# Inputs of an LSTM kept in contiguous tiles per pass and step, in an 8-core kernel of four graph layers

## The diff under test

Each step's input gets a tile of its own per pass, contiguous in the order in which the products read it: `even`, `in3`, `in4` in f32 for first steps, `odd_hi`/`odd_lo`, `in3_hi`/`in3_lo`, `in4_hi`/`in4_lo` for the others. At the end of passes 1 to 3 VectorE writes, where a node goes into the next pass's input, narrower products straight into these tiles, and keeps the whole state in `odd`, `h_p2`, `h_p3`. Nodes that a pass doesn't change are copied over by ScalarE (`relay_after`, ten copies behind the last tanh of a round), and VectorE derives their lo parts. `st_full` is filled by ScalarE in pass 4, and its last columns by VectorE at the end. No input product of passes 2 to 4 reads a strided view any more. Counts and sizes of matmuls stay.

```diff
...
+        W2, W3, W4 = N // 2, N // 3, N // 4
+        def laid(name, parts, nw, dt=F32):
+            return sb(name, [D, parts, OWN * nw], dt, side="right")
+        even, odd, h_p2, h_p3 = laid("even", 1, W2), laid("odd", 1, W2), laid("h_p2", 1, W2), laid("h_p3", 1, W3)
+        odd_hi, odd_lo = laid("odd_hi", 1, W2, F32R), laid("odd_lo", 1, W2, F32R)
+        in3, in4 = laid("in3", 1, W3), laid("in4", 1, W4)
+        in3_hi, in3_lo = laid("in3_hi", 2, W3, F32R), laid("in3_lo", 2, W3, F32R)
+        in4_hi, in4_lo = laid("in4_hi", 3, W4, F32R), laid("in4_lo", 3, W4, F32R)
+        def some(tile, part, nw, first, step, count, batches=slice(0, OWN)):
+            by_window = tile[:, part, :].rearrange("p (b w) -> p b w", w=nw)
+            return by_window[:, batches, first:first + (count - 1) * step + 1:step]
...
+            def full_input(self):
+                return self.of_windows({2: even, 3: in3, 4: in4}[self.p], 0)
+            def split_input(self):
+                if self.p == 1:
+                    return self.nodes(st_hi), self.nodes(st_lo)
+                hi, lo = {2: (odd_hi, odd_lo), 3: (in3_hi, in3_lo), 4: (in4_hi, in4_lo)}[self.p]
+                return self.of_windows(hi, self.t - 1), self.of_windows(lo, self.t - 1)
...
                         need(pe, h_full, st.needs)
+                        if st.p == 3:
+                            need(pe, relaid, 1)
                     elif st.needs:
-                        need(pe, h_lo, st.splits)
+                        need(pe, h_lo, LOS_BEFORE[st.p, st.t, st.a])
+                        if st.p == 3:
+                            need(pe, relaid_lo, st.t)
                     for gate in st.gates:
                         if st.n >= 2:
                         out = st.flat(st.banks[gate])
                         if st.first and st.needs:
-                            mm = pe.matmul(out, weights(st, lstm_w[:, 0], gate), st.nodes(st_full),
+                            mm = pe.matmul(out, weights(st, lstm_w[:, 0], gate), st.full_input(),
                                            start=True, stop=True)
                         else:
-                            hi, lo = st.nodes(st_hi), st.nodes(st_lo)
+                            hi, lo = st.split_input()
                             pe.matmul(out, weights(st, wih_hi, gate), hi, start=True, stop=False)
                             pe.matmul(out, weights(st, wih_lo, gate), hi, start=False, stop=False)
                             mm = pe.matmul(out, weights(st, wih_hi, gate), lo, start=False, stop=st.first)
...
+                def relay(out, src):
+                    act.copy(out, src).then_inc(relaid, 1)
+                def relay_after(p, t):
+                    if (p, t) == (2, 0):
+                        act.wait_ge(h_full, 2)
+                        relay(some(in3, 0, W3, 0, 2, W3 // 2), some(even, 0, W2, 0, 3, W3 // 2))
+                        relay(some(in3_hi, 0, W3, 1, 2, W3 // 2), some(even, 0, W2, 2, 3, W3 // 2))
+                        relay(some(in3_hi, 1, W3, 0, 2, W3 // 2), some(even, 0, W2, 1, 3, W3 // 2))
+                    elif (p, t) == (3, 0):
+                        relay(some(in4, 0, W4, 0, 1, W4), some(even, 0, W2, 0, 2, W4))
+                        relay(some(in4_hi, 1, W4, 0, 1, W4), some(even, 0, W2, 1, 2, W4))
+                    elif (p, t) == (3, 1):
+                        act.wait_ge(h_kept, 4)
+                        relay(some(in4_hi, 0, W4, 0, 1, W4), some(h_p2, 0, W2, 0, 2, W4))
+                        relay(some(in4_hi, 2, W4, 0, 1, W4), some(h_p2, 0, W2, 1, 2, W4))
+                    elif (p, t) == (4, 0):
+                        nodes = st_full[:].rearrange("p (b n) -> p b n", n=N)
+                        relay(nodes[:, :, 0:N:2], some(even, 0, W2, 0, 1, W2))
+                        act.wait_ge(relaid, RELAID - 1)
+                        act.copy(nodes[:, :, 1:N:2], some(h_p2, 0, W2, 0, 1, W2)).then_inc(relaid, 1)
+                    elif (p, t) == (4, 1):
+                        nodes = st_full[:].rearrange("p (b n) -> p b n", n=N)
+                        act.wait_ge(h_kept, 5)
+                        act.wait_ge(relaid, RELAID)
+                        act.copy(nodes[:, :, 2:N:3], some(h_p3, 0, W3, 0, 1, W3)).then_inc(relaid, 1)
...
                 def state_of(st):
-                    a, c = st.a, slice(0, st.cols)
+                    a = st.a
                     o, tanh = st.flat(act_o[a]), st.flat(h_new[a])
-                    full = st.nodes(st_full) if st.last else tanh
                     need(dve, tanh_done, st.n + 1)
-                    dve.tensor_tensor(full, o, tanh, ALU.mult).then_inc(h_full, 1)
-                    if st.split:
-                        hi = st.nodes(st_hi)
-                        dve.tensor_tensor(hi, o, tanh, ALU.mult).then_inc(h_hi, 1)
-                        need(dve, h_hi, st.index_of_split + 1)
-                        dve.tensor_tensor(st.nodes(st_lo), full, hi.bitcast(F32), ALU.subtract).then_inc(h_lo, 1)
+                    if not st.last:
+                        dve.tensor_tensor(tanh, o, tanh, ALU.mult).then_inc(h_full, 1)
+                        return
+                    if st.p == STEPS:
+                        need(dve, relaid, RELAID + 1)
+                        dve.tensor_tensor(st.nodes(st_full), o, tanh, ALU.mult).then_inc(h_full, 1)
+                        return
+                    def product(out, first, step, count, done):
+                        at = slice(first, first + (count - 1) * step + 1, step)
+                        dve.tensor_tensor(out, o[:, :, at], tanh[:, :, at], ALU.mult).then_inc(done, 1)
+                    if st.p == 1:
+                        product(st.of_half(even), 0, 2, W2, h_full)
+                        product(st.of_half(odd), 1, 2, W2, h_kept)
+                        product(st.of_half(odd_hi), 1, 2, W2, h_hi)
+                        parts = [(odd_hi, odd_lo, 0, W2, 0, 1, odd, 0, 1, W2)]
+                    elif st.p == 2:
+                        third = W3 // 2
+                        product(some(in3, 0, W3, 1, 2, third, st.own), 1, 3, third, h_full)
+                        product(some(h_p2, 0, W2, 0, 1, W2, st.own), 0, 1, W2, h_kept)
+                        product(some(in3_hi, 0, W3, 0, 2, third, st.own), 0, 3, third, h_hi)
+                        product(some(in3_hi, 1, W3, 1, 2, third, st.own), 2, 3, third, h_hi)
+                        parts = [(in3_hi, in3_lo, 0, W3, 0, 2, h_p2, 0, 3, third),
+                                 (in3_hi, in3_lo, 1, W3, 1, 2, h_p2, 2, 3, third)]
+                    else:
+                        need(dve, relaid, RELAID - 2)
+                        product(some(in4, 0, W4, 2, 3, 10), 2, 4, 10, h_full)
+                        product(some(h_p3, 0, W3, 0, 1, W3), 0, 1, W3, h_kept)
+                        product(some(in4_hi, 0, W4, 1, 3, 11), 1, 4, 11, h_hi)
+                        product(some(in4_hi, 1, W4, 0, 3, 11), 0, 4, 11, h_hi)
+                        product(some(in4_hi, 2, W4, 2, 3, 10), 3, 4, 10, h_hi)
+                        parts = [(in4_hi, in4_lo, 0, W4, 1, 3, h_p3, 1, 4, 11),
+                                 (in4_hi, in4_lo, 1, W4, 0, 3, h_p3, 0, 4, 11),
+                                 (in4_hi, in4_lo, 2, W4, 2, 3, h_p3, 3, 4, 10)]
+                    kept[0] += 1
+                    need(dve, h_kept, kept[0])
+                    for hi, lo, part, nw, first, step, full, src, src_step, count in parts:
+                        his[0] += 1
+                        need(dve, h_hi, his[0])
+                        own = st.own
+                        dve.tensor_tensor(some(lo, part, nw, first, step, count, own),
+                                          some(full, 0, st.kept_windows, src, src_step, count, own),
+                                          some(hi, part, nw, first, step, count, own).bitcast(F32),
+                                          ALU.subtract).then_inc(h_lo, 1)
+                def relay_low(needed, lo, hi, part, nw, first, step, src, src_first, src_step, count):
+                    need(dve, relaid, needed)
+                    dve.tensor_tensor(some(lo, part, nw, first, step, count), some(src, 0, W2, src_first, src_step, count),
+                                      some(hi, part, nw, first, step, count).bitcast(F32), ALU.subtract) \
+                       .then_inc(relaid_lo, 1)
+                def relay_after(p, t):
+                    if (p, t) == (2, 0):
+                        relay_low(2, in3_lo, in3_hi, 0, W3, 1, 2, even, 2, 3, W3 // 2)
+                        relay_low(3, in3_lo, in3_hi, 1, W3, 0, 2, even, 1, 3, W3 // 2)
+                    elif (p, t) == (3, 0):
+                        relay_low(5, in4_lo, in4_hi, 1, W4, 0, 1, even, 1, 2, W4)
+                    elif (p, t) == (3, 1):
+                        relay_low(6, in4_lo, in4_hi, 0, W4, 0, 1, h_p2, 0, 2, W4)
```

(41 more changed lines are left out.)

## What the kernel has to compute

```python
for p in range(1, MAX_SKIP + 1):          # 1 to 4
    nw = Tv // p                          # Tv = 128 nodes
    wins = h[:, :nw * p, :].reshape(Bv * nw, p, Hd)
    last = _lstm_last(Wih[p - 1], Whh[p - 1], bih[p - 1], bhh[p - 1], wins)
    idx = jnp.arange(nw) * p + (p - 1)
    h = h.at[:, idx, :].set(last.reshape(Bv, nw, Hd))

def step(carry, x_t):                     # of _lstm_last, from zero states
    h, c = carry
    g = x_t @ Wih.T + h @ Whh.T + bias
    i, f, gg, o = jnp.split(g, 4, axis=-1)
    c = jax.nn.sigmoid(f) * c + jax.nn.sigmoid(i) * jnp.tanh(gg)
    h = jax.nn.sigmoid(o) * jnp.tanh(c)
```

## Baseline

| | |
|---|---|
| time, median of 3 | 417.16 us (416.98 to 418.3) |
| profiled execution | 417.61 us, its span 415.9 us (slowest core) |
| LSTM, first product after pass 1's to last state | 349.3 to 406.9 us of the span |
| end of the span | layer norm and store, 406.9 to 415.9 us |
| granted TensorE clock, 349 to 406.9 us | 1.00 |
| weight load of an input product (lines 1516 to 1518), mean, beside the matmuls | 202 to 205 ns |

### One profiled run, no edit

How to read it: one execution, slowest core, us unless ns; L and a number is a source line. 1 busy time by engine, 2 the same in 40 slices (tenths; PEclk the granted TensorE clock), 3 DMA queues, 4 the chain that set the end, 5 groups by cost and what they waited for, 6 DMA issues and landing times. The chain is left out here.

```text
span 415.9 us, 10200 instructions; the slowest of 8 cores (411.0 to 415.9 us)
## 1 busy us (share of the span) xinstructions
PE 375.6 (90%) x3261; PEld 314.6 (76%) x3267; DVE 273.6 (66%) x1321; ACT 311.8 (75%) x753; POOL 231.1 (56%) x350
## 2 busy tenths in 40 slices
PE   5888699999999999999999999877799789799992
PEld 2467588999999999999999999776344266656681
DVE  4547667878878878878878888525555662642445
ACT  3369688999999999999999999528598334633450
POOL 4545677998898889889889876852000120000002
PEclk8689699999999999999999999969999999999998
DMA  3784644563463464464454350000500000000001
GB/s 87 160 203 107 144 101 125 135 151 84 124 153 82 124 155 97 114 148 103 112 147 103 84 122 2 0 2 1 202 2 0 1 2 0 0 2 0 0 2 50
DMA packets 38279, 33.59 MB, mean 81 GB/s; under 512 B 4177, under 2 KB 29650, under 8 KB 38098
## 3 DMA queue, kind: packets, MB, share of 16 engines
q1 hardware_dynamic: 38226, 32.94, 31.9%
HBM read 11.43 MB, written 0.52 MB: 29 GB/s over the span
## 5 line engine op out<-in xcount | busy, mean ns | idle before, releaser
L721 ACT ACTIVATE work_a<-work_a 128x128 f32<-128x128 f32 x256 | 88.4, 504 | 2.2 <-DVE work_a L911 2.2
L911 DVE CUSTOM_DVE_ANT_0 work_a<-bank,mask 128x128 f32<-128x128 f32 x256 | 58.8, 286 | 34.3 <-PE bank L508 19.0
L499 PE MATMUL bank<-w_l,work_a 128*128 128x128 f32 x384 | 56.0, 284 | 3.1 <-ACT work_a L682 3.1
L499 PEld LDWEIGHTS bank<-w_l,work_a 128*128 128x128 f32 x384 | 50.4, 195 | 5.1 <-ACT work_a L682 3.8
L567 PE MATMUL bank<-k_head,q_pairs 128*128 128x256 f32 x256 | 44.7, 297 | 4.2 <-issue 2.8
L676 ACT ACTIVATE probs_hi<-bank 128x512 f16<-128x512 f32 x64 | 44.7, 698 | 5.0 <-PE bank L508 5.0
L847 DVE SCALAR_TENSOR_TENSOR probs_lo<-bank,probs_hi 128x512 f16<-128x512 f32 x64 | 43.2, 675 | 7.0 <-ACT probs_hi L676 7.0
L682 ACT COPY work_a<-bank 128x384 f32<-128x384 f32 x64 | 37.2, 583 | 11.5 <-PE bank L472 11.4
L508 PE MATMUL bank<-ident,work_a 128*128 128x128 f32 x256 | 39.2, 276 | 5.4 <-ACT work_a L721 3.3
L567 PEld LDWEIGHTS bank<-k_head,q_pairs 128*128 128x128 f32 x256 | 37.4, 193 | 8.3 <-issue 5.8
L520 PEld LDWEIGHTS bank<-v_parts,probs_hi 128*128 128x128 f16 x768 | 38.4, 97 | 2.6 <-DVE probs_lo L847 1.3
(11 more groups left out here) (175 smaller groups left out, 1020.1 us busy)
## 6 DMA issues: line engine op xcount, KB each, us to landing
q_pairs<-q_parts SPq DMA_DIRECT2D x64, 128.0 KB, 2.3
k_head<-k_parts SPq DMA_DIRECT2D x64, 128.0 KB, 2.5
work_a<-in_xt SPq DMA_DIRECT2D x16, 256.0 KB, 3.3
k_head<-k_parts SPq DMA_DIRECT2D x64, 64.0 KB, 2.1
work_a<-in_x SPq DMA_DIRECT2D x16, 256.0 KB, 3.3
lstm_w<-in_lstm_w SPq DMA_DIRECT2D x1, 2048.0 KB, 7.6
out<-fin SPq DMA_DIRECT2D x2, 256.0 KB, 2.0
wqkv<-in_wqkv SPq DMA_DIRECT2D x1, 192.0 KB, 3.1
```

Source lines behind the costliest of these rows:

```text
L499: mm = pe.matmul(z_bank(y)[:, b * D:(b + 1) * D], agg3[:, b % 2, k * N:(k + 1) * N], w_l1[:, k, :], start=(k == 0), stop=(k == 2))
L721: e = act.activation(scores[:, b % 2, cols], scores[:, b % 2, cols], ACT.Exp, bias=neg_max[:, b % 2, h:h + 1], scale=-1.0)
L911: op = dve.tensor_tensor_reduce(scores[:, b % 2, cols], (S0, S1)[b % 2][:, cols], mask[:], -1.0, 3.0e38, ALU.add, ALU.min, neg_max[:, b % ...
```

## Expected

The prediction took TensorE to bound the kernel where the change acts, then the recurrence. Savings of 3.3 + 5 + 1.9 + 0.5 - 0.5, about 10 us, gave 407.0 us, range 403.5 to 411.0.

## Timing with the edit

The kernel now needs 2.4% less time.

With the change the kernel took 407.75 us (median of four; 407.36 to 409.4) against 417.27 (median of four; 416.98 to 418.3). The ratio is 0.9757, 95% interval 0.9727 to 0.9787: 2.4% faster, and inside the range forecast.

What follows compares the result with a forecast made beforehand.

Steps and rivals of the forecast that it cites:

- The price of a contiguous product: LSTM's 84 strided products: to fall to 0.12 to 0.16 us, as four contiguous ones elsewhere took 0.12 us each.
- The strongest way to be slower: Weight loads hold contiguous products at 0.2 us, and all copies, some 5 us, lie on the recurrence: 420 us; slower 0.03.
- First steps: First steps of passes 3 and 4: to fall towards 1.3 to 1.7 us, from 2.95 us in pass 4.
- The recurrence: With input products out of the way, it bounds a step of pass 4 at about 3.8 us, before about 4.5.
- The parts listed for the 3.8: Pass 4 step: one hidden gate 0.43 us, three activations of 0.47 and one tanh, three VectorE operations of 0.43.
- Pass 3: LSTM pass 3: about 5 us saved.
- Pass 2: LSTM pass 2: about 2.5 us saved from 24 products, less 0.6 for VectorE's longer list at the end.
- ScalarE's copies: Ten copies, mostly falling where ScalarE waits for the hidden product; 0.5 us lost for those that don't.
- Pass 4: LSTM pass 4: 0.7 us saved per step, about 3.3 us in the pass with its first step.
- Ends of passes: Ends of passes 1 to 3: 0.5 us saved from narrower first products.

## Looking back

### Why the prediction was right, and where its terms were off

**The main cause is the stride of TensorE's moving operand.** The forecast was that the kernel gets about 10 us faster, to 407.0 us, because contiguous input products are cheaper and TensorE bounded the LSTM. It took 407.75 us. With the contiguous tiles kept, but their elements spread 2, 3 and 4 words apart as the old kernel read them, and every product, copy and wait left in place, 10.3 of the LSTM's 11.2 us came back (45.78 to 56.04 us; 56.96 before). The split fp32r products alone brought back 7.8 us, the f32 products of the first steps in passes 3 and 4 alone 2.1.

**The price of a contiguous product was read from another stage, and held.** From start to start an fp32r product of 256 contiguous columns elsewhere in the old trace took 0.12 us, so 0.12 to 0.16 was forecast for the LSTM's; they measured 0.12, and 0.15 at 336 columns (0.23 and 0.30 to 0.32 before). The strongest way to be slower was that weight loads of some 0.2 us each would hold the products at 0.2 us. Weight loads still show 0.19 us each in the trace after, but they overlap: successive products with other weights start 0.12 us apart.

**First steps.** Their six f32 instructions were forecast to fall towards 1.3 to 1.7 us from 2.95 us in pass 4, beside 1.59 us for as many in pass 2. Read the same way, with the time that the last one runs on behind its start, they took 1.56 us in pass 4 and 1.96 in pass 3, the latter above the forecast. From the first of them to the start of the next product it is 1.29 us (381.43 to 382.72) and 1.55 (368.51 to 370.06); before 2.36 and 2.31. The forecast took the stride for the reason, although the same instructions in pass 2, also strided, were fast, and gave no reason for that. It was right, because pass 2's stride is only 2 words: spreading the inputs 3 and 4 words apart alone made them slow again at an unchanged granted clock of 1.00.

**The recurrence takes over, as forecast, but is a little longer.** The recurrence is the chain from one hidden state to the next: hidden product, three gates on ScalarE, two operations on VectorE, tanh on ScalarE, the new state on VectorE. A step of pass 4 was put at 3.8 us with the products out of the way; it is 3.96. The parts listed for the 3.8 add up to only 3.5 to 3.6. The part that was mis-sized is the first link: a gate's two hidden instructions take 0.71 us until ScalarE can start and not 0.43, which is their time from start to start alone, while the three activations take 1.35 and not 1.41; the handoffs between engines, which the list left out, add 0.02 to 0.04 us each. That the recurrence does bound was shown by leaving out a third of the split products of passes 3 and 4: the steps stayed the same to 0.01 us. This is also why the products' saving doesn't all appear. The 84 of them fell by 0.11 us (24 in pass 2), 0.16 (24 in pass 3) and 0.11 (36 in pass 4), some 10.4 us, while giving their stride back costs only 7.8. Of the 2.6 us that don't show, some 0.9 belong to pass 3 and 1.8 to pass 4. There TensorE now waits for the new state, by the timeline 0.37 us ahead of pass 3's last hidden product and 0.54 and 0.56 ahead of pass 4's last two, 1.5 us together.

**Terms by pass.** The number came out close in part because misses cancelled. These steps of the sum missed:

- Pass 3: about 5 us forecast, 4.3 measured. No steps were listed for this pass. From its first product to its first hidden one the time fell from 6.51 to 3.64 us, from there to the second hidden one only from 5.94 to 4.74 (372.15 to 376.89), where the recurrence now bounds, and from there to pass 4 from 4.76 to 4.54.
- Pass 2: 2.5 us less 0.6 for a longer VectorE list at its end. The products gave 2.6. The list cost only 0.1: from the last chunk's first gate to its cell it is 2.85 us, before 2.74. Six operations stand there in place of three, but five of them are narrow (84 elements) and start 0.2 us apart, so the list takes 1.26 us (365.23 to 366.49) against 1.14 (367.71 to 368.85). The narrower last product, 0.27 us in place of 0.43, gives as much back at the start of pass 3.
- ScalarE's copies: 0.5 us charged, none found. In the changed kernel the step of pass 4 with the two widest copies takes 3.96 us (384.50 to 388.46), the next one, with a single copy, 3.96 too (388.46 to 392.42). The two end just as the next gate comes ready, hidden product at 384.50 us plus 0.71:

```profile
383.90 0.64 ACT L1623 COPY st_full<-even 128x512 f32<-128x512 f32 x1
384.57 0.66 ACT L1643 COPY st_full<-h_p 128x512 f32<-128x512 f32 x1
385.24 0.48 ACT L1612 ACTIVATE act_f<-bank,gate_bias 128x256 f32<-128x256 f32 x1
```

These are lines of ScalarE's timeline after the change (start us, us, what). The last has no wait noted ahead of it, though two copies stand there that the old kernel had not: they fill ScalarE's wait for TensorE. In pass 2 three copies do hold a gate back by about 0.5 us (361.86 instead of 361.33, hidden product at 360.62 plus 0.71), but that pass ends on TensorE's products of the other chunk. No run left the copies out, so a cost hidden in pass 2 or 3 of some 0.1 us isn't excluded.

- Pass 4: 3.3 us forecast, with 0.7 us for each step, and 3.5 measured. Of these 2.5 came ahead of the first hidden product (5.57 to 3.07 us), where first step and input products still count in full, and 0.56 in each of the two steps between hidden products; from the last hidden product to the last state it takes 0.1 longer.
- Ends of passes: 0.5 forecast, 0.65 in pass 1 and, within pass 3's 4.3, some 0.3 to 0.4 with the strides put back.

The terms that gave more than forecast (pass 2 by 0.8, pass 4 by 0.2, copies by 0.5, pass 1's end by 0.15) and the one that gave less (pass 3 by 0.7) leave 11.2 us in the LSTM against 10 forecast. The whole kernel's ratio gives 10.1 us (interval 8.9 to 11.4) and its medians 9.5. Part of the gap was seen in the profiled executions: the slowest core after entered the LSTM 0.8 us later than the slowest core before (350.09 and 349.30 us).

### What to carry to other kernels

Look at the step of the moving operand before counting matmuls: compare the start-to-start time of the same product, same type and columns, where it reads contiguously and where it reads with a stride, in one trace. If TensorE bounds the stage, laying the operand out contiguously when it is written can be nearly free, as here, where narrow writes and copies fitted in the waits of engines that weren't the bottleneck. Then count the recurrence that lies below, with the full time from a product's start to ScalarE's (0.71 us here) and with the handoffs: once it bounds, taking further products away gives nothing, as leaving out 20 of 60 here showed.

### What the runs showed of the hardware

How much a stride of the moving operand costs depended on its type. From the start of one product to the next, at a granted clock of 1.00, with the stride as the only difference between the kernel after the change and those with spread tiles (for f32 at 2 words, the same step of pass 2 in the old kernel):

| moving operand | contiguous | 2 words apart | 3 words | 4 words |
|---|---|---|---|---|
| fp32r, 256 columns | 0.12 us | 0.23 | not run | 0.23 |
| fp32r, 336 columns | 0.15 us | not run | 0.31 | not run |
| f32 (per instruction), 256 columns | 0.20 to 0.21 us | 0.20 | not run | 0.39 to 0.40 |
| f32, 336 columns | 0.26 us | not run | 0.39 | not run |

The f32 row is the time from the first of six instructions to the next product, divided by six: (382.72 - 381.43) / 6 after the change, (382.73 - 380.35) / 6 with `in4` spread, (358.90 - 357.67) / 6 in pass 2 of the kernel before, where the change's contiguous `even` gives (359.01 - 357.83) / 6. So fp32r paid about double at any stride tried, and f32 nothing at 2 words, 1.5 times at 3 and 1.8 times at 4.

The Trainium skill, page "SBUF — State Buffer", section "Door 1: The DMA port swizzle", says that SBUF has lines of 16 bytes, that it takes at least two accesses in a line for full bandwidth, that each access in a new line is penalized, and that fp32 can be strided up to 4 elements for free. With f32 the two accesses per line agree: elements 2 words apart, two to a line, cost nothing, and wider strides did. The figure of 4 does not hold here: f32 at 3 words took 0.39 us against 0.26. Nor does fp32r follow, at 2 words 0.23 against 0.12. Here the measurement decides. Why a 2-word stride doubles one type and not the other no run shows.
